# Making the masked decay values on ScalarE and not on GpSimd

## What was changed

`mask` moves from the GpSimd program to the ScalarE program, at the same places of `PLAN`. GpSimd made one product of 128x1024 per part; ScalarE makes 8 activations of 128x128 per part, each a Copy of the fp16 triangle scaled by one column of `a`. The scale is read as fp32, so VectorE writes both parts of `a` as fp32 as well (one more small instruction per tile).

```diff
-        a16 = sb("a16", [P, 2, NC * H], F16)
+        a16 = sb("a16", [P, NC * H], F16)
+        a32 = sb("a32", [P, 2, NC * H])
...
-                then(v.tensor_copy(a16[:, 0, :], low))
-                v.tensor_tensor(a16[:, 1, :], low, a16[:, 0, :], ALU.subtract).then_inc(sem["a16_done"], 1)
+                then(v.tensor_copy(a16[:, :], low))
+                then(v.tensor_copy(a32[:, 0, :], a16[:, :]))
+                v.tensor_tensor(a32[:, 1, :], low, a16[:, :], ALU.subtract).then_inc(sem["a16_done"], 1)
...
+            def mask(t, c, grp):
+                k = NC * t + c
+                if c == 0:
+                    se.wait_ge(sem["tr_full"], (XT + 1) * (t + 1))
+                    se.wait_ge(sem["silu"], CT * (t + 1))
+                se.wait_ge(sem["a16_done"], t + 1)
+                se.wait_ge(sem["dk_full"], 4 * (k - 1) + 2 * grp + 2)
+                for part in range(2):
+                    for h in range(HG):
+                        n = c * H + grp * HG + h
+                        i = act(am[:, 2 * grp + part, h * P:(h + 1) * P], tri_le16[:, :], ACT.Copy,
+                                scale=a32[:, part, n:n + 1])
+                i.then_inc(sem["am_done"], 1)
...
-            def mask(t, c, grp):
-                k = NC * t + c
-                if c == 0:
-                    po.wait_ge(sem["tr_full"], (XT + 1) * (t + 1))
-                    po.wait_ge(sem["silu"], CT * (t + 1))
-                po.wait_ge(sem["a16_done"], t + 1)
-                po.wait_ge(sem["dk_full"], 4 * (k - 1) + 2 * grp + 2)
-                for part in range(2):
-                    av = a16[:, part, c * H + grp * HG:c * H + (grp + 1) * HG]
-                    i = g.tensor_tensor(am[:, 2 * grp + part, :].rearrange("p (h i) -> p h i", h=HG),
-                                        av.unsqueeze(2).broadcast_to([P, HG, P]),
-                                        tri_le16[:, :].unsqueeze(1).broadcast_to([P, HG, P]), ALU.mult)
-                    if part:
-                        i.then_inc(sem["am_done"], 1)
```

More of the change, by code:

```diff
@@ L1183, in ffn_store @@
                 act(x1[:, c, :], x1[:, c, :], ACT.Identity, bias=nm, scale=r).then_inc(sem["out_norm"], 1)
-            does = dict(setup=setup, inw=inw, outw=outw, ffw=ffw, u_split=u_split, mix=mix, gate=gate, decay=decay,
+            does = dict(setup=setup, inw=inw, outw=outw, ffw=ffw, u_split=u_split, mix=mix, gate=gate, mask=mask, decay=decay,
                         rms=rms, turn_y=turn_y, x1_norm=x1_norm, turn_x1=turn_x1, up=up, up_end=up_end,
@@ L1291, in ffn_last @@
                 row_scale(t, c, "out_mv", "out_nm")
-            does = dict(setup=setup, mix=mix, mask=mask, xs=xs_,
+            does = dict(setup=setup, mix=mix, xs=xs_,
                         new_state=new_state, skip=skip, rms=rms, project=project_out, ffn_last=ffn_last)
```

## The program it belongs to

```python
dA_cs = jnp.cumsum(dtc * A, axis=2)
diff = dA_cs[:, :, :, None, :] - dA_cs[:, :, None, :, :]
L = jnp.exp(jnp.where(mask[None, None, :, :, None], diff, -jnp.inf))
CB = jnp.einsum('bcin,bcjn->bcij', Cc, Bc)
M = CB[..., None] * L * dtc[:, :, None, :, :]
y_diag = jnp.einsum('bcijh,bcjhp->bcihp', M, xc)
```

## Where the time went without the edit

| what | before |
|---|---|
| profiled execution, its own time | 1831.78 us |
| its span | 1830.5 us |
| PE busy | 1656.4 us (90%) |
| DVE (VectorE) busy | 1274.6 us (70%) |
| ACT (ScalarE) busy | 700.8 us (38%) |
| POOL (GpSimd) busy | 645.5 us (35%) |
| L1235, mask products on POOL, 128 instructions | 257.6 us, mean 2036 ns |
| chain that ended last, by engine | PE 45%, DVE 27%, issue 8%, ACT 8%, POOL 6% |
| chain, L1259 (state decay on POOL) | 3% |
| stretch 992 to 1019 us: PE, DVE, ACT, POOL busy | 25.59, 21.40, 8.79, 18.88 us of 27.00 |

### Its profile

One profiled execution on the slowest core, in us unless ns is written; L12 is line 12 of the kernel. 1 busy time (PEld: TensorE's weight loads), 2 busy tenths in 40 slices (PEclk: granted clock), 3 DMA queues, 4 the chain that ended last, 5 costly groups with the idle time before them and its releaser, 6 DMA issues.

```text
span 1830.5 us, 22283 instructions
## 1 busy us (share of the span) xinstructions
PE 1656.4 (90%) x8300; PEld 857.0 (47%) x8300; DVE 1274.6 (70%) x2049; ACT 700.8 (38%) x1119; POOL 645.5 (35%) x571
## 2 busy tenths in 40 slices
PE   4468879999999989999899989999899998999798
PEld 2234434555444544454445544445444544445443
DVE  6787796766757677577767677676775777667544
ACT  5734443334433344323533344333443235333322
POOL 2255500465024720266104640247202660056400
PEclk9678889999999999999999999999999999999999
DMA  5144420001000010001000010000100000000000
GB/s 197 71 148 160 151 81 1 1 26 39 7 1 12 18 41 1 1 18 42 11 1 2 28 35 7 1 16 16 39 1 1 18 24 7 0 1 24 12 1 23
DMA packets 26827, 58.66 MB, mean 32 GB/s; under 512 B 5728, under 2 KB 6240, under 8 KB 24672
## 3 DMA queue, kind: packets, MB, share of 16 engines
q1 hardware_dynamic: 26720, 57.24, 9.1%
HBM read 48.85 MB, written 8.39 MB: 31 GB/s over the span
## 4 chain that ended last, share of the span: by engine, by line
PE 45%; DVE 27%; issue 8%; ACT 8%; POOL 6%; DMA 0%; DVEq 0%; POOLq 0%; ACTq 0%
PE psF L593 20%; PE psM L440 8%; PE psF L602 8%; DVE work L867 4%; DVE work L812 3%; POOL S L1259 3%; PE psF L574 2%; DVE work L858 2%; DVE work L892 2%; ACT work L1130 2%; DVE S L885 1%; PE psF L526 1%; DVE st L912 1%; DVE work L897 1%; PE psM L574 1%
## 5 line engine op out<-in xcount | busy, mean ns | idle before, releaser
L1235 POOL TENSOR_TENSOR work<-a,tri_le 128x1024 f16<-128x1024 f16 x128 | 257.6, 2036 | 532.1 <-PE psM L489 532.1
L593 PE MATMUL psF<-x1T,Wup 128*128 128x512 f16 x1024 | 243.7, 381 | 13.8 <-DVE work L941 12.4
L593 PE MATMUL psF<-x1T,Wgate 128*128 128x512 f16 x1024 | 241.9, 379 | 0.0
L440 PE MATMUL psM<-uTs,Win 128*128 128x512 f16 x960 | 225.4, 389 | 9.0 <-DVE Win L696 3.8
L602 PE MATMUL psF<-Wdown,hid 128*128 128x512 fp8e4 x1024 | 229.1, 379 | 0.4 <-DVE hid L951 0.4
L440 PE MATMUL psM<-Win,uTs 128*128 128x512 f16 (+1 forms) x1152 | 204.2, 327 | 3.5 <-DVE work L892 3.5
L951 DVE TENSOR_TENSOR hid<-work,hid 128x512 f16<-128x512 f32 x128 | 110.7, 865 | 136.6 <-ACT hid L1163 136.6
L812 DVE SCALAR_TENSOR_TENSOR work<-work,cw 128x512 f32<-128x512 f32 x240 | 179.8, 749 | 5.7
L1172 ACT ACTIVATE work<-psF,wsc 128x512 f32<-128x512 f32 x128 | 87.3, 687 | 215.1 <-PE psF L593 205.2
L593 PEld LDWEIGHTS psF<-x1T,Wup 128*128 128x128 fp8e4 x1024 | 99.9, 98 | 129.7 <-DVE work L941 15.9
L593 PEld LDWEIGHTS psF<-x1T,Wgate 128*128 128x128 fp8e4 x1024 | 100.2, 98 | 121.2 <-issue 0.5
(11 more groups left out here) (168 smaller groups left out, 2429.9 us busy)
## 6 DMA issues: line engine op xcount, KB each, us to landing
uTf<-in_uT SPq DMA_DIRECT2D x8, 1024.0 KB, 5.6
hid<-in_W_upT SPq DMA_DIRECT2D x8, 1024.0 KB, 4.8
res<-in_u SPq DMA_DIRECT2D x32, 256.0 KB, 2.7
hid<-in_W_gateT SPq DMA_DIRECT2D x8, 1024.0 KB, 4.8
hid<-in_W_downT SPq DMA_DIRECT2D x8, 1024.0 KB, 5.4
out_y<-x SPq DMA_DIRECT2D x32, 256.0 KB, 2.0
hid<-in_W_inT SPq DMA_DIRECT2D x4, 512.0 KB, 8.1
work<-in_W_inT SPq DMA_DIRECT2D x1, 2048.0 KB, 12.7
```

Source lines behind the costliest of these rows:

```text
L440: i = mm(bank, w if channels_out else x, x if channels_out else w, start=(kd == 0 and wi == ui), stop=(kd == KD - 1 and wi == 1))
L593: ins = mm(bank[:, :], Wm[:, kd, e * P:(e + 1) * P], x1T[:, i, kd, :], start=(kd == 0 and i == 0), stop=(kd == KD - 1 and i == 1))
L1235: i = g.tensor_tensor(am[:, 2 * grp + part, :].rearrange("p (h i) -> p h i", h=HG), av.unsqueeze(2).broadcast_to([P, HG, P]), tri_le16[:, ...
```

## Timing with the edit

New time over old: 1.0175, so slower.

The kernel after took 1865.22 us, median of 4 runs (1863.82 to 1867.24), against 1833.38 us before. The ratio is 1.0175, 95% interval 1.0159 to 1.019: slower by 32 us. In what follows a difference is a run's ratio to the kernel before, which was measured again beside each experiment (medians 1835.0 and 1835.3 us), turned into us by multiplying with 1833.4; so it isn't the plain difference of two medians. Each interval is about 0.3% wide, that is, about 3 us to either side.

A forecast was written before the change was run, and what follows sets the result against it. It took TensorE as busy nearly all the time in phase 2's chunks (25.6 of 27 us), GpSimd's masks mostly off the path. Sum: 1833 + 14 + 12 - 6 = 1853 us; predicted 1852 us, range 1825 to 1885.

The forecast's parts named there:

- 14 us for 24 chunks: Phase 2 chunks: late evictions of the turned y delay the output projection; 0.2 to 1.2 us each, 5 to 29 us.
- 12 us for 7 boundaries: Tile boundaries: 32 copies ahead of the FFN Tanh delay matmuls wanting the banks it frees; 1 to 3 us each.
- 6 us of relief for VectorE: Whole kernel: less contention for VectorE, with the masks off GpSimd, gives back some 6 us.
- The cost of a copy: ScalarE's 1,024 activations of 128 columns: 0.23 to 0.30 us each back to back, about 270 us in all.
- the delayed Tanh and the bank that it frees: Tile boundaries: copies (7.4 to 9.6 us) precede the FFN Tanh, whose freed banks the matmuls want; 1 to 3 us each.
- The delay that it named: Each chunk: masks between the gate's Tanh and y's eviction start the output projection 0.3 to 1.4 us late.
- The way to the other side: Late ScalarE work fits slack, VectorE's chain products shorten over 0.5 us a chunk: 1818 us; faster by over 0.3%: chance 0.20.

## Looking back

### Why the prediction was right, and where its sum was not

**The main cause.** The kernel got 32 us slower because ScalarE's copies, 0.295 us for each 128 columns (32 in 9.44 us), stand in its queue ahead of work that TensorE soon waits for, at two kinds of places. In tile 0 nothing covers the wait: with tile 0's masks put back on GpSimd the kernel took 1848.6 us, 18.3 us less by the ratios to the kernel before, which took 1835 us beside these runs. Between the phases of the other seven tiles a block of 9.44 us overruns the slack: with these blocks put back it took 1845.5 us, 21.3 us less by the same measure. The rest of the move, the masks of chunks 1 to 3 of tiles 1 to 7, is a gain of 9.7 us. With each 8 copies made one activation of 1,024 columns (4.25 us a block, with the scale of one head for all 8), in the same places, it took 1821.7 us, which is 13.9 us faster than before the change.

**The direction and the total.** The prediction said slower, 1852 us, with 1825 to 1885; 1865 us lies inside a wide range. Its sum was 14 us for 24 chunks and 12 us for 7 boundaries, less 6 us of relief for VectorE. The runs give 18.3 us for tile 0, 21.3 us for the boundaries and -9.7 us for the other chunks with their relief. The misses partly offset each other, so that the total came this close is in part luck.

**The cost of a copy: right, at the upper edge.** It was put at 0.23 to 0.30 us back to back, from activations of 64 and 192 columns at 256 and 337 ns. It was 0.295 us; the profile's mean of 396 ns for one includes overlap with the next. 8 copies of 128 columns took 2.4 us, one of 1,024 columns 1.06 us. The Trainium skill, page "VectorE: DVE Perf Modes", section "The TRN2 errata — SBUF-src ops pay a fixed extra latency per instruction", says that ScalarE pays a fixed extra time per instruction on SBUF sources, once for a large tile and each time for many small ones. The runs agree.

**Tile 0: the term that was missing.** The prediction read one tile from the middle and multiplied. Its sum has 24 chunks, the three of tile 0 at the price of any other (about 0.6 us each), and 7 boundaries, and nothing for the block ahead of tile 0's first chunk, where ScalarE also takes the weights' absolute sums while GpSimd made the masks beside it. Tile 0 cost 18.3 us. With only its first two masks put back on GpSimd the kernel took 1856.9 us, which is 10.5 us of it: TensorE's wait for the weight sum had grown from 8.65 to 16.91 us. The other 7.8 us belong to its later masks; there the wait of TensorE's transposes for a LayerNorm grew from 1.33 to 5.63 us.

**The boundaries: right mechanism, too small.** 7 times 1 to 3 us, 12 in all, were expected, and the delayed Tanh and the bank that it frees were named. It was 21.3 us, 3.0 us each, the upper end of that range: the copies took the upper end of theirs, 9.44 us for 32, and beside the 1.90 us at the FFN's up matmuls there were 0.88 us more in the first chunk behind. Why this second step arises is open.

**The chunks: wrong sign.** The sum put 14 us of loss on the 24 chunks, and 6 us of relief against it in the whole kernel. The delay that it named is there: from the gate's Tanh to the output projection 6.68 us against 5.39, within the 0.3 to 1.4 us expected. But with the masks of chunks 1 to 3 of tiles 1 to 7 alone on ScalarE, the kernel took 1825.9 us, 9.7 us less than before. The step that failed is "less contention for VectorE gives back some 6 us"; its size was too small. With the masks of tiles 1 to 7 left out on every engine the kernel took 1817.3 us, 16.3 us less than before: that is what GpSimd's products had cost, up to 7 us of it through TensorE's clock. The gate product, which the chain runs through, fell from a mean of 1084 to 786 ns, with the masks left out and with chunks 1 to 3 on ScalarE alike. In the latter run VectorE's product with `dt` fell as well, from 2218 to 1266 ns. The prediction saw this product at 2.74 us in its own rows and counted it, but it runs beside other GpSimd work than the masks; which of VectorE's instructions ran beside the masks, the prediction didn't ask.

**The way to the other side** was named as this very effect, with over 0.5 us a chunk. The relief was real (16.3 us in 28 chunks), and it was outweighed by tile 0 and the boundaries.

### What to carry to other kernels

Moving work to an idle engine puts it in that engine's queue: look at each place for what stands right behind the block and who waits for it, and the start of the kernel is a place of its own that a tile from the middle doesn't show. The length of the block decides, so 8 small instructions in place of a wide one can turn a gain into a loss. And the move also ends what the work did to its neighbours: leave it out on every engine in one run, and price and relief come apart.

### What the runs showed that wasn't expected

The contention depends on who meets whom, and a delay can remove it. VectorE's product with `dt` took 2218 ns on average before, 2217 ns with the masks left out, and 1262 ns with the copies on ScalarE. In the chunk that was read it then began at 1044.60 us, after the two GpSimd products that it ran beside before (1040.74 to 1044.50). The prediction had seen this for one product; that it holds in nearly every chunk, and is worth 31 us of VectorE's busy time which no one had moved, was not foreseen. With the wide activations, which hold ScalarE up less, the mean was back at 2217 ns.

TensorE's slow pieces changed their place. Before, tiles 1 to 6 each have a piece at 1.2 GHz in their second chunk (granted clock 0.50 from 1029.6 to 1032.5 us in tile 4, matmuls 427 ns apart and not 213). After, tiles 2 to 6 have it in the FFN work behind the last chunk (granted clock 0.50 from 1152.5 to 1155.9 us), and about as long. A comparison of two kernels chunk by chunk then shows a gain in one place and a loss in another that are one piece moved.
